# ScalarE writes the high part of wd, and the high part of the tokens is copied later

## What was changed

ScalarE now writes the two copies of wd's high part (`high_coefs`), which VectorE did with one copy; VectorE keeps the subtraction for the low part (`low_coefs`). The reciprocal moves from m = 5 to the end of `decays` at m = 4. The limits and the carried decay move from m = 6 to m = 7. The rounding copy of the tokens' high part (`high_part`) moves on ScalarE from right behind the squares for the norm to behind `copy_out`; on GpSimd `low_part` moves behind the first `convolve`.

```diff
@@ ScalarE
-            def square_and_high(U, p):
+            def square(U, p):
                 ...
                 nc.scalar.activation(xhi[:].bitcast(F32), xn[p][:], ACT.Square, accum_out=nsq[:]).then_inc(nsq_done, 1)
+
+            def high_part(U, p):
                 act.wait_ge(nsq_done, U + 1)
                 nc.scalar.activation(xhi[:], xn[p][:], ACT.Copy).then_inc(hi_done, 1)
+            def high_coefs(U, j, c):
+                bank, _ = bank_use(f"sm.{j}", c)
+                act.wait_ge(coef_step, 8 * U + 8)
+                wdf = wd[:].rearrange("p t q h n c -> p (t q) h n c")
+                bqn = wb[bank][:, 2 * P:3 * P].rearrange("p (a n) -> p a n", n=2 * NB)
+                bqd = bqn.unsqueeze(2).to_broadcast([P, 2 * TS, 2, 2 * NB])
+                nc.scalar.activation(wdf[:, :, :, :, 0], bqd, ACT.Copy).then_inc(wd_high, 1)
+                nc.scalar.activation(wdf[:, :, :, :, 1], bqd, ACT.Copy).then_inc(wd_high, 1)
...
                         scale_last(q + 1, f)
-                        square_and_high(U, 1 - j)
+                        square(U, 1 - j)
                         tanh_dt(U, j, c)
                         expand(U)
                         scale_taps(f"xrB.{j}", q + 1, f, c)
                         copy_out(T, j, c)
+                        high_part(U, 1 - j)
                         silu_gate(0, T, j, c)
+                        high_coefs(U, j, c)
                         copy_coefs(0, U, j, c)
@@ GpSimd
+                        convolve(f"xrA.{j}", q, f, c)
                         low_part(U, 1 - j)
-                        convolve(f"xrA.{j}", q, f, c)
                         add_residual(T, j, c)
@@ VectorE, decays (m = 4)
+                dve.wait_ge(coef_step, n0 + 6)
+                nc.vector.reciprocal(ip[:], pp[p][:].rearrange("p g t -> p (g t)")).then_inc(coef_step, 1)
@@ VectorE, input_coefs (m = 5)
-                dve.wait_ge(coef_step, n0 + 6)
-                nc.vector.reciprocal(ip[:], pp[p][:].rearrange("p g t -> p (g t)")).then_inc(coef_step, 1)
@@ VectorE, limits_and_wd (m = 6)
-            def limits_and_wd(U, p, j, c):
+            def low_coefs(U, j, c):
...
-                dve.wait_ge(coef_step, n0 + 8)
-                nc.vector.tensor_copy(wdf[:, :, :, :, 0:2], bqn.unsqueeze(2).unsqueeze(4).to_broadcast([P, 2 * TS, 2, 2 * NB, 2]))\
-                    .then_inc(coef_step, 1)
-                dve.wait_ge(coef_step, n0 + 9)
+                dve.wait_ge(wd_high, 2 * U + 2)
+                nc.vector.tensor_tensor(wdf[:, :, :, :, 2], bqn.unsqueeze(2).to_broadcast([P, 2 * TS, 2, 2 * NB]),
+                                        wdf[:, :, :, :, 0].bitcast(F32), ALU.subtract).then_inc(bank_free[bank], 1)
+
+            def limits(U, p):
+
                 nc.vector.tensor_scalar(lim[p][:, 0, :], ip[:], CLIP, None, ALU.mult)
                 nc.vector.tensor_scalar(lim[p][:, 1, :], ip[:], -CLIP, None, ALU.mult)
                 nc.vector.tensor_copy(pcar[:], pp[p][:, :, TS - 1]).then_inc(coef_done, 1)
...
                             if m == 6:
-                                limits_and_wd(U, 1 - j, j, c)
+                                low_coefs(U, j, c)
+                            if m == 7:
+                                limits(U, 1 - j)
```

More of the change, by code:

```diff
@@ L194, in build @@
         coef_step = sem("coef_step")
+        wd_high = sem("wd_high")
         coef_done = sem("coef_done")
@@ L680, in _ @@
             normalise(0, 0)
-            square_and_high(0, 0)
+            square(0, 0)
+            high_part(0, 0)
             scale_last(0, 1)
@@ L687, in _ @@
             scale_taps("xrB.1", 1, 1, None)
+            high_coefs(0, 1, None)
             copy_coefs(0, 0, 1, None)
@@ L867, in decays @@
                 dve.wait_ge(coef_done, U)
-                n0 = 9 * U
+                n0 = 8 * U
                 ad = ps[:, 3 * P:3 * P + ITEMS]
@@ L897, in input_coefs @@
                                         ALU.mult).then_inc(coef_step, 1)
-            def limits_and_wd(U, p, j, c):
+            def low_coefs(U, j, c):
                 bank, _ = bank_use(f"sm.{j}", c)
                 bq = wb[bank][:, 2 * P:3 * P]
-                n0 = 9 * U
+                wdf = wd[:].rearrange("p t q h n c -> p (t q) h n c")
+                bqn = bq.rearrange("p (a n) -> p a n", n=2 * NB)
+                dve.wait_ge(wd_high, 2 * U + 2)
+                nc.vector.tensor_tensor(wdf[:, :, :, :, 2], bqn.unsqueeze(2).to_broadcast([P, 2 * TS, 2, 2 * NB]),
+                                        wdf[:, :, :, :, 0].bitcast(F32), ALU.subtract).then_inc(bank_free[bank], 1)
+            def limits(U, p):
                 nc.vector.tensor_scalar(lim[p][:, 0, :], ip[:], CLIP, None, ALU.mult)
@@ L906, in limits_and_wd @@
                 nc.vector.tensor_copy(pcar[:], pp[p][:, :, TS - 1]).then_inc(coef_done, 1)
-                dve.wait_ge(coef_step, n0 + 8)
-                wdf = wd[:].rearrange("p t q h n c -> p (t q) h n c")
-                bqn = bq.rearrange("p (a n) -> p a n", n=2 * NB)
-                nc.vector.tensor_copy(wdf[:, :, :, :, 0:2], bqn.unsqueeze(2).unsqueeze(4).to_broadcast([P, 2 * TS, 2, 2 * NB, 2]))\
-                    .then_inc(coef_step, 1)
-                dve.wait_ge(coef_step, n0 + 9)
-                nc.vector.tensor_tensor(wdf[:, :, :, :, 2], bqn.unsqueeze(2).to_broadcast([P, 2 * TS, 2, 2 * NB]),
-                                        wdf[:, :, :, :, 0].bitcast(F32), ALU.subtract).then_inc(bank_free[bank], 1)
             def update(T, i, p, first=False):
@@ L983, in _ @@
             input_coefs(0, 0, 1, None)
-            limits_and_wd(0, 0, 1, None)
+            low_coefs(0, 1, None)
+            limits(0, 0)
             with dve.Fori(0, SETS) as s:
```

## The program it belongs to

```python
xr, gate = jnp.split(x @ W_in.T, 2, axis=-1)
xc = silu(depthwise_conv(xr + t_emb[:, None, :], W_conv, taps=4) + b_conv)
xn = layernorm(xc) * ln_g + ln_b
Bm, Cm, dt = jnp.split(xn @ W_xproj.T, 3, axis=-1)
Ad = 1.0 + 0.01 * jnp.tanh(dt @ W_dt.T + b_dt) * -jnp.tanh(A_log)
Bd = Bm * jnp.minimum(norm(xn), 1.0)
def step(h, inputs):
    ad, bd, xt, ct = inputs
    h = jnp.clip(h * ad[:, :, None] + bd[:, :, None] * xt[:, None, :], -10.0, 10.0)
    return h, jnp.einsum('bd,bdh->bh', ct, h)
y = scan(step, h0, (Ad, Bd, xn, Cm)) + D * xn
out = x + y * silu(gate) @ W_out.T
```

## Baseline

| what | value |
|---|---|
| time, median of 3 runs | 5195.41 us (5188.68 to 5202.87) |
| the profiled execution's own time | 5194.53 us |
| its span | 5192.7 us |
| mean granted TensorE clock | 0.97 of full speed |
| busy TensorE matmul | 4864.4 us, 94% |
| busy VectorE | 3576.0 us, 69% |
| busy ScalarE | 2915.7 us, 56% |
| busy GpSimd | 3206.3 us, 62% |
| the chain that ended last, by engine | TensorE 76%, VectorE 9%, issue 7%, ScalarE 4%, GpSimd 3% |
| squares of deviations (L607), first and last start | 65.2 and 5138.4 us, 128 tiles apart |
| queue's waits for the high part (L213 for L649) | 1750.8 us in 128 waits |

### One profiled run, no edit

One profiled execution on the slowest core, in us unless ns is written; L12 is line 12 of the kernel. 1 busy time (PEld: TensorE's weight loads), 2 busy tenths in 40 slices (PEclk: granted clock), 3 DMA queues, 4 the chain that ended last, 5 costly groups with the idle time before them and its releaser, 6 DMA issues.

```text
span 5192.7 us, 96069 instructions
## 1 busy us (share of the span) xinstructions
PE 4864.4 (94%) x27251; PEld 2757.6 (53%) x27251; DVE 3576.0 (69%) x4913; ACT 2915.7 (56%) x7605; POOL 3206.3 (62%) x2739
## 2 busy tenths in 40 slices
PE   5999999999999999999999999999999999999998
PEld 4555555555555555555555555555555555555554
DVE  3776776677677667667676767667666767766766
ACT  5555555555655555555556556555555565565554
POOL 4666656666665666566566656666665666566665
PEclk8999999999999999999999999999999999999999
DMA  2221221221112112212211121122112121211221
GB/s 98 71 67 62 67 71 60 68 70 64 66 64 72 65 63 70 69 59 69 69 64 66 64 72 63 65 70 68 62 66 70 64 66 63 71 65 64 70 69 60
DMA packets 282845, 348.42 MB, mean 67 GB/s; under 512 B 74561, under 2 KB 141633, under 8 KB 282577
## 3 DMA queue, kind: packets, MB, share of 16 engines
q1 hardware_dynamic: 282832, 348.28, 20.1%
HBM read 111.27 MB, written 33.82 MB: 28 GB/s over the span
## 4 chain that ended last, share of the span: by engine, by line
PE 76%; DVE 9%; issue 7%; ACT 4%; POOL 3%; SPq 0%; DVEq 0%; DMA 0%; POOLq 0%; ACTq 0%
PE wb L359 16%; PE wb L392 16%; PE wb L459 13%; PE py L440 13%; PE px L428 5%; PE wb L380 4%; DVE st L927 3%; PE wb L414 3%; PE wb L371 2%; DVE lim L904 2%; PE py L448 2%; DVE wd L913 1%; DVE wd L910 1%; ACT oc L634 1%; PE wb L403 1%
## 5 line engine op out<-in xcount | busy, mean ns | idle before, releaser
L927 DVE CUSTOM_DVE_ANT_0 st<-px,st,lim 128x1024 f32<-128x1024 f32 x2032 | 2635.5, 1339 | 1161.4 <-issue 1089.8
L392 PE MATMUL wb<-win,xg 128*128 128x512 f32 x2048 | 1090.3, 671 | 32.8 <-ACT oc L634 32.8
L359 PE MATMUL wb<-xt,win 128*128 128x256 f32 x4192 | 996.1, 386 | 10.2 <-ACT later L588 10.0
L744 POOL TENSOR_TENSOR tap<-tap,later 128x512 f32<-128x512 f32 x786 | 965.0, 1228 | 47.1 <-ACT later L588 5.8
L440 PE MATMUL py<-st,lhc 128*32 128x512 f32 x8208 | 986.9, 598 | 5.0 <-DVE yt_lo L938 5.0
L753 POOL TENSOR_TENSOR nmean<-sums 128x1 f32<-128x1 f32 x129 | 25.0, 194 | 1332.9 <-ACT xn L600 1332.9
L359 PEld LDWEIGHTS wb<-xt,win 128*128 128x128 f32 x4192 | 769.4, 191 | 131.5 <-issue 30.9
L392 PEld LDWEIGHTS wb<-win,xg 128*128 128x128 f32 x2048 | 400.8, 211 | 555.9 <-issue 483.3
L588 ACT ACTIVATE later<-wb,wc 128x256 f32<-128x256 f32 x1572 | 644.5, 498 | 0.0
L663 ACT ACTIVATE cf<-wb 128x512 fp32r<-128x512 f32 x258 | 153.4, 595 | 740.4 <-PE wb L414 740.4
L640 ACT ACTIVATE sg<-wb 128x512 f32<-128x512 f32 x256 | 153.2, 598 | 728.0 <-PE wb L392 727.8
(11 more groups left out here) (98 smaller groups left out, 6207.2 us busy)
## 6 DMA issues: line engine op xcount, KB each, us to landing
stack<-xhi SPq DMA_DIRECT2D x2064, 64.0 KB, 1.9
stack<-xn SPq DMA_DIRECT2D x2064, 32.0 KB, 1.8
xt<-in_xT SPq DMA_DIRECT2D x66, 512.0 KB, 4.0
xg<-in_xT SPq DMA_DIRECT2D x129, 256.0 KB, 3.4
res<-in_xtok SPq DMA_DIRECT2D x129, 256.0 KB, 2.6
out<-res SPq DMA_DIRECT2D x129, 256.0 KB, 2.2
win<-in_w_in SPq DMA_DIRECT2D x1, 4096.0 KB, 12.3
st<-in_w_out SPq DMA_DIRECT2D x1, 2048.0 KB, 17.7
```

Of the source, the lines that this page charges most:

```text
L359: mm = nc.tensor.matmul(wb[bank][:, part * CH:(part + 1) * CH], win[:, kd, blk * P:(blk + 1) * P], xt[:, kd, :], start=(kd == 0), stop=(kd ...
L392: mm = nc.tensor.matmul(wb[bank][:], src[:, kd, :], win[:, kd, DI + h * HALF:DI + (h + 1) * HALF], start=(kd == 0), stop=(kd == KD - 1))
L744: nc.gpsimd.tensor_tensor(acc, acc, later[q % 2][tap - 1][:, :, :, 0:n].rearrange("p k n x -> p (k n) x"), ALU.add)\
L927: nc.vector._custom_dve(ADD_SAT, out=st[t % 2][:, g, :], in0=px[i % 2][:], in1=before, s0=lim[p][:, 0, col:col + 1], s1=lim[p][:, 1, col:c ...
```

## Measured

New time over old: 1.1212, so slower.

The changed kernel takes 5827.02 us (median; 5825.48 to 5828.84) against 5199.01 us of the kernel before in the same comparison. The ratio is 1.1212, with a 95% interval of 1.1192 to 1.1231. The profiled execution has a span of 5827.0 us at a mean granted clock of 0.954 (5192.7 us and 0.97 before). Lines from ScalarE on stand one or more further down: L634 is L635 now, L607 is L608, L649 is L652, L913 is L922.

The account below looks back on a forecast made before the run. TensorE was taken to bound the kernel. Its contraction starting at 29.1 us instead of 24.7 adds 4.4 us to each of 128 tiles of 39.6 us, some 560 us: 5750 us, range 5610 to 5850.

Parts of the forecast that it names:

- The wait for wd vanishes: TensorE's wait for the low part of wd, 231.4 us or 1.8 us a tile, should nearly vanish.
- The stacking becomes one serial row behind the output's copy: SyncE's stacking issues all run serially behind the output's copy, so the next tile's squares start at 24.2 us, not 18.6.
- the sum: From the output copy's start: copy, high part, signalling, SyncE's issues and other loads and stores, together 23.0 us.
- The contraction follows the squares: TensorE's contraction starts some 4.9 us behind ScalarE's squares, at about 29.1 us instead of 24.7.
- The gain at wd lies inside the new wait: The time won at TensorE's wait for wd falls within its new wait, so it doesn't shorten the tile.
- The rest of the tile is unchanged.: Beyond the contraction's later start nothing in the tile changes, so each of 128 tiles grows by 4.4 us.
- The way to the other side: Squares keep enough slack that stacking sets only the next tile's first product: near 5130 us; faster by over 0.3%, chance 0.05.
- The value of the edit at wd by itself: Removing TensorE's wait for the low part of wd, taken alone, would be worth up to 230 us.

## Review

### Why the prediction was right, and where it was off

The main cause of the measured outcome is the move of the tokens' high part behind the output's copy. With that move alone, made in the kernel before, the kernel took 5825.34 us; with the whole change 5827.02; with the whole change but the move 4932.79; with nothing 5197.89 to 5199.01.

- **The wait for wd vanishes.** The prediction said that TensorE's 1.8 us a tile in front of the turned wd would nearly go. It went from 231.4 to 4.1 us. Right.
- **The stacking becomes one serial row behind the output's copy.** Counted from the start of the output's copy, the sum made 23.0 us to the end of the last issue, and put the next tile's squares at 24.2 us instead of 18.6. The trace has issues of 7.7, 7.5, 2.5 and 2.5 us without a wait in between, their end at 22.7 us in tiles without a load of xt (the input, loaded for every second tile) and 23.4 in tiles with one, and squares at 24.0 and 24.7. Right, to 0.2 us in the mean. Two readings beside the sum were off: the squares follow the last issue by 1.3 us where they wait for it, not by up to 1.7, and the stacking of before began 7.3 us ahead of the output's copy, not about 9. With the squares sent to another buffer, so that they don't wait for these DMAs, 379 us came back (5447.63 us), and with the high part copied in front of the output's copy 265 us (5562.03 us).
- **The contraction follows the squares.** It was put 4.9 us behind them, at 29.1 us; it follows by 4.6, at 28.6 and 29.3. Right. The 24.7 us of before that this was set against come from one of the eight tiles at the start of a new set; the others have the contraction at 23.9 us (tiles of 38.6 us) or at 25.6 (tiles of 40.25 us), 25.0 in the mean. So the contraction is really 4.1 us later, not 4.4.
- **The gain at wd lies inside the new wait.** Right: without the edit at wd TensorE waits 135 us for wd and 66 for the stacked rows, with it 4 and 201, and the total is the same.
- **"The rest of the tile is unchanged."** This is the term that was mis-sized, and why 4.4 us a tile became 5.0 (4.1 from the contraction's delay and 0.9 from this). From contraction to output copy 14.9 us were taken over (14.6 in ordinary tiles of before); measured are 15.0 in the tiles with a load of xt and 16.0 in the others. In the others TensorE has stood idle for 4.8 us in one piece, the granted clock behind it is 0.50 (2515.30 to 2517.50 us), and the contraction takes 3.30 us instead of 1.92. With 16.0 and 15.0 the two kinds of tile come to 44.6 and 44.2 us. The mean over all 128 tiles is 44.6 (39.6 us before, and 634.3 us of longer span shared by 128); the last 0.2 us come from nine tiles of about 47 us, eight of them in pairs 32 tiles apart, where a new set starts.
- **The way to the other side** asked for slack in front of the squares, so that only the first product of the next tile would be gated, near 5130 us. There was too little: before, the squares followed the last stacking issue by 1.7 to 4.0 us, of which 1.3 are needed, so the slack was 0.4 to 2.7 us; the last issue now ends 6.5 us later. What the prediction passed over is that the sixteenth of the 32 issues does gate that product too, by 1.6 us a tile, and that xt comes 3.2 us late in every second tile. Both lie in front of the contraction and are covered by its delay, so they add nothing here; with the squares out of the way they did show: that kernel took 5447.63 us, 515 us more than the one with the whole change but the move (4932.79), and so 250 us more than the kernel before.
- **The value of the edit at wd by itself** was given as up to 230 us; with all of the change but the move it brings 265 (4932.79 us). The bound left out the clock: the gate products were busy for 1090.3 us before and for 968.5 without the wait for wd in front of them, 122 us less.

### What to carry to other kernels

Before a copy is moved to fill an engine's idle time, list everything that is released by it, down to the transfers that an otherwise idle queue issues: here a copy of 1.06 us had 32 issues of 0.62 us behind it and, through the reuse of its buffer, the next tile's squares. An engine that waits long isn't one with slack. SyncE waited 1750.8 us for this copy before the change and 2725.4 us after it, when its issues were 41% of the chain: its wait comes at the start of a row whose end had 0.4 to 2.7 us to spare. And a wait that TensorE loses is worth its length only if no second one is due right behind it, and may be worth more where the clock had dropped behind it.

### What the runs showed of the hardware

**TensorE's clock stood at half behind waits of 1.8 us.** In the kernel before the wait for wd is 1.78 us in nearly every tile, and the clock behind it fell in some tiles and not in others: 70 tiles take about 40.25 us and 49 about 38.6 us, and the eight at the start of a new set 39.7 or 41.3. Windows of the kernel before, one tile of the slower kind, from before the wait to behind it (the stretch, its length, busy time and count of TensorE's matmuls, its weight loads, VectorE, ScalarE and GpSimd, then the granted clock, the DMA share and GB/s):

```profile
2465.00:2468.00 3.00, 3.00 (x22) 0.75 (x14) 3.00 (x3) 0.05 (x1) 2.84 (x3) 1.00 0.14 49
2468.00:2470.00 2.00, 0.22 (x5) 0.04 (x1) 1.97 (x6) 0.00 (x0) 0.50 (x1) 1.00 0.15 50
2470.00:2472.00 2.00, 2.00 (x6) 1.10 (x7) 2.00 (x2) 0.60 (x1) 0.00 (x0) 0.62 0.28 100
2472.00:2474.00 2.00, 2.00 (x4) 0.84 (x3) 0.41 (x1) 0.00 (x0) 0.00 (x0) 0.53 0.45 168
2474.00:2476.00 2.00, 2.00 (x15) 0.91 (x17) 0.10 (x1) 1.07 (x2) 0.00 (x0) 1.00 0.21 75
```

Full clock, 0.22 us of work in 2 us, then 0.62 and 0.53, then full again. The six gate products behind the wait took 4.44 us there and 2.74 us in the next tile, where the clock stayed full: 1.7 us, about as much as the wait itself. With nothing but the move of the tokens' high and low parts made in the kernel before, the wait for wd was 1.02 us, and these six products took 2.74 to 2.84 us in every tile read. What decides between two tiles with the same wait, no run here shows. The Trainium skill, "TensorE: Matmul & The Clock Gate", section "What's actually happening", knows two states, 1.2 and 2.4 GHz. The traces agree: stretches that lie inside one state show 0.50 or 1.00, and others are mixtures.

**VectorE's small instruction ends with a large one of GpSimd.** Of the two writes of the limits (16 elements a partition) the first took 1.06 us in this tile of the kernel before and the second 0.16. Timeline of the kernel before:

```profile
2507.69 1.07 POOL L748 TENSOR_TENSOR tap<-tap,cterm 128x512 f32<-128x512 f32 x1
...
2507.74 1.06 DVE L904 TENSOR_SCALAR lim<-ip 128x16 f32<-128x16 f32 x1
...
2508.71 0.16 DVE L905 TENSOR_SCALAR lim<-ip 128x16 f32<-128x16 f32 x1
```

L904 ends 0.04 us behind GpSimd's instruction. Over all tiles it takes 1008 ns on average there, 170 ns in the changed kernel, where GpSimd is idle at that moment, and 279 ns with the token move alone, where it meets another phase of GpSimd's work. So about two fifths of the 1.8 us that TensorE waited for wd was this: with the token move alone, and VectorE's code for wd untouched, L904's instruction is 0.73 us shorter and the wait is 1.02 us a tile, 0.76 us less. The Trainium skill, "SBUF — State Buffer", section "Who interferes with whom", calls the port pair that VectorE and GpSimd share an exclusive lock; the end of L904 at GpSimd's end agrees with that.
